# A post-norm transformer in 24 overlapped rounds: first softmax group, shifted input and last normalisation put at other places

### What does this kernel compute?

```python
def attn_layer(x, Wqkv, qs, ksc, Wo):
    q, k, v = split(x @ Wqkv)            # 16 heads of 64
    q = l2norm(q) * qs
    k = l2norm(k) * ksc
    q = q * cos * scale + rotate_half(q) * sin * scale
    k = k * cos * inv + rotate_half(k) * sin * inv
    return local_attention(q, k, v) @ Wo  # windows of 32, each looks at itself and the one before

for i in range(6):
    x = attn_layer(shift_tokens(x), ...) + x
    x = ffn_layer(shift_tokens(x), ...) + x   # layer norm, a * gelu(gate), W2
```

### What does the change do?

1. First group of scores: differences follow the maxima at once on VectorE, and the exponential comes ahead of chunk 2's copy on ScalarE. On TensorE, chunk 2 stands between the two held value windows.
2. GpSimd does the last division ahead of the third rotary sum.
3. The first head sums stand ahead of the third scores instead of behind the first value products.
4. The shifted input of a round is written by four DMAs, issued before the third swap, instead of two ScalarE copies in the layer norm.
5. The semaphores' starting credits are given by GpSimd instead of the DMA queue's engine, in both halves; round 0's value weights use four banks; round 0's first scores, maxima and differences and its held windows move into `front`.

```diff
             @block.gpsimd
             def _(pool):
+                for s in signals:
+                    pool.sem_inc(s.handle, s.per)
...
+        def weight_bank(l, j):
+
+            return ps_a[:, 1 if l else 1 - j // 2, j % 2, :]
...
             def _(sp):
-                sp.dma_start(x1, xT[:]).then_inc(x1_out, 16)
-                for s in signals:
-                    sp.sem_inc(s.handle, s.per)
...
+                def shift(r):
+                    if r >= 2:
+                        sp.wait_ge(pe_vw.handle, pe_vw.at(r - 1, 0))
+                        sp.wait_ge(pool_xs.handle, pool_xs.at(r - 2, 1))
+                    if r >= NB:
+                        sp.wait_ge(dve_ff.handle, dve_ff.at(r - NB + 1, 0))
+                    for n in range(4):
+                        rows, late = slice(32 * n, 32 * n + 32), n // 2
+                        sp.dma_start(xs[rows, r % 2, late:], xT[rows, batch_at(r, T - late)])\
+                            .then_inc(xs_in[r % 2].handle, 16)
+
                 def swaps(r):
 
                     for j in range(NQ):
                         s = j % RING
+                        if j == 2 and 0 < r < ROUNDS - 1:
+                            shift(r + 1)
...
 # gpsimd, slot
                     times_sin(rn, 3)
+                    divide(r, 3)
                     rotated(rn, 3)
-                    divide(r, 3)
...
 # tensor, front
-                    for q in range(NQUAD):
-                        norms(0, q)
+                    norms(0, 0)
+                    norms(0, 1)
+                    scores(0, 0, 0)
+                    scores(0, 0, 1)
+                    norms(0, 2)
+                    for w in range(NW - HELD, NW):
+                        weighted_values(0, w)
+                    norms(0, 3)
...
 # tensor, slot
-                    scores(r, 0, 0)
-                    scores(r, 0, 1)
-                    for w in range(NW - HELD, NW):
-                        weighted_values(r, w)
-                    chunks(2, 4)
+                    else:
+                        scores(r, 0, 0)
+                        scores(r, 0, 1)
+                        weighted_values(r, NW - 2)
+                    chunks(2, 3)
+                    if r:
+                        weighted_values(r, NW - 1)
+                    chunks(3, 4)
                     scores(r, 1, 0)
                     scores(r, 1, 1)
                     chunks(4, 6)
                     turn(r, 0)
+                    pe.wait_ge(dve_ff.handle, dve_ff.at(r, 0))
+                    head_sums(rn, 0)
                     scores(r, 2, 0)
                     scores(r, 2, 1)
                     chunks(6, 8)
                     values(r, 0)
-                    pe.wait_ge(dve_ff.handle, dve_ff.at(r, 0))
-                    head_sums(rn, 0)
                     head_sums(rn, 1)
...
 # scalar, slot
-                    for w in range(NW - HELD, NW):
-                        keep_values(r, w)
-                    chunks(2, 3)
+                    else:
+                        for w in range(NW - HELD, NW):
+                            keep_values(r, w)
                     exps(r, 0)
-                    chunks(3, 6)
+                    chunks(2, 6)
...
                     if rn + 1 < ROUNDS:
-                        shift(rn + 1)
                         high_part(rn + 1)
...
 # vector, slot
                     cos(0, 1)
-                    maxima(r, 0)
+                    if r:
+                        maxima(r, 0)
+                    if r:
+                        differences(r, 0)
                     cos(1, 2)
-                    differences(r, 0)
-                    cos(2, 3)
                     totals(r, 0)
-                    cos(3, 4)
+                    cos(2, 4)
                     maxima(r, 1)
                     differences(r, 1)
```

More of the change, by code:

```diff
@@ L770, in second_half @@
         pool_rot, pool_wqk = sig("pool_rot", 4), sig("pool_wqk", 2)
-        act_xs, pool_xs = sig("act_xs", 3), sig("pool_xs", 1)
+        xs_in = [sig("xs_in%d" % n, 16 * 4) for n in range(2)]
+        act_xs, pool_xs = sig("act_xs", 1), sig("pool_xs", 1)
         pe_qk, act_raw, act_sqr, pe_n2 = sig("pe_qk", NC), sig("act_raw", NC), sig("act_sqr", NC), sig("pe_n2", NQUAD)
@@ L792, in second_half @@
         f_out = sig("f_out", 32)
-        signals = [v for v in list(locals().values()) if isinstance(v, Signal)] + swapped
+        signals = [v for v in list(locals().values()) if isinstance(v, Signal)] + swapped + xs_in
         def rounds(front, slot, last):
@@ L861, in front @@
                 def front():
+                    shift(0)
+                    shift(1)
+                    sp.dma_start(x1, xT[:]).then_inc(x1_out, 16)
                     load_ffn(0)
@@ L885, in _ @@
             def _(pool):
+                for s in signals:
+                    pool.sem_inc(s.handle, s.per)
+                pool.sem_inc(pool_wqk.handle, pool_wqk.per)
+                pool.sem_inc(pool_rot.handle, pool_rot.per)
                 def tables(l):
@@ L903, in low_part @@
                 def low_part(r):
-                    pool.wait_ge(act_xs.handle, act_xs.at(r, 3))
+                    pool.wait_ge(act_xs.handle, act_xs.at(r, 1))
                     pool.wait_ge(pe_qk.handle, pe_qk.at(r, 0))
@@ L970, in project @@
                         pe.wait_ge(pool_wqk.handle, pool_wqk.at(r // NB, 2))
-                        pe.wait_ge(act_xs.handle, act_xs.at(r, 3))
+                        pe.wait_ge(act_xs.handle, act_xs.at(r, 1))
                         pe.wait_ge(pool_xs.handle, pool_xs.at(r, 1))
@@ L992, in value_weights @@
                         pe.wait_ge(dve_cos.handle, dve_cos.at(l * NB, NC if l else 0))
-                    if j >= 2:
+                    if j >= 2 and l:
                         pe.wait_ge(act_wvo.handle, act_wvo.at(l, j - 1))
@@ L997, in value_weights @@
                         c = 2 * g + j // 2
-                        mm = nc.tensor.matmul(ps_a[:, 1, j % 2, g * P:(g + 1) * P], wvT[half, c, :], wo[half, c, :],
+                        mm = nc.tensor.matmul(weight_bank(l, j)[:, g * P:(g + 1) * P], wvT[half, c, :], wo[half, c, :],
                                               start=g == 0, stop=g == NG - 1, skip_group_check=True)
@@ L1128, in front @@
                         value_weights(0, j)
-                    pe.wait_ge(act_wvo.handle, act_wvo.at(0, 4))
+                    pe.wait_ge(act_wvo.handle, act_wvo.at(0, 2))
                     for i in range(NC):
@@ L1151, in slot @@
                     if r == 0:
-                        pe.wait_ge(dve_qk.handle, dve_qk.at(r, NC))
+                        pe.wait_ge(dve_qk.handle, dve_qk.at(r, NC - 2))
                         chunks(0, 2)
-                    scores(r, 0, 0)
-                    scores(r, 0, 1)
-                    for w in range(NW - HELD, NW):
-                        weighted_values(r, w)
-                    chunks(2, 4)
+                    else:
[6 more added lines that the diff above has]
+                    chunks(3, 4)
                     scores(r, 1, 0)
@@ L1246, in shifted @@
                     nc.scalar.activation(dst[64:P, 1:T], xT[64:P, batch_at(r, T - 1)], ACT.Copy).then_inc(done.handle, 1)
[L1248 to L1253, removed]
                 def high_part(r):
-                    act.wait_ge(act_xs.handle, act_xs.at(r, 2))
+                    act.wait_ge(xs_in[r % 2].handle, xs_in[r % 2].at(r // 2, 16 * 4))
                     act.wait_ge(pe_qk.handle, pe_qk.at(r, 0))
@@ L1275, in keep_weights @@
                     act.wait_ge(pe_vw.handle, pe_vw.at(l * NB, 0))
-                    nc.scalar.activation(wvo[:, j, :, :].rearrange("p g n -> p (g n)"), ps_a[:, 1, j % 2, :], ACT.Copy)\
+                    nc.scalar.activation(wvo[:, j, :, :].rearrange("p g n -> p (g n)"), weight_bank(l, j), ACT.Copy)\
                         .then_inc(act_wvo.handle, 1)
@@ L1332, in front @@
                     act.wait_ge(c_ok, 4)
-                    shift(0)
                     high_part(0)
@@ L1336, in front @@
                         keep_weights(0, j)
-                    shift(1)
                     for i in range(NC):
@@ L1343, in front @@
                     inverse(0)
+                    for w in range(NW - HELD, NW):
+                        keep_values(0, w)
                 def slot(r):
@@ L1420, in _ @@
             def _(dve):
-                nc.vector.memset(xs[:, :, 0:1], 0.0).then_inc(c_ok, 1)
+                nc.vector.memset(xs[64:P, :, 0:1], 0.0).then_inc(c_ok, 1)
                 nc.vector.memset(shift_col[:], float(0.5 * LN_SHIFT * np.log(2.0))).then_inc(c_ok, 1)
@@ L1523, in front @@
                     rotated(NQ - 1)
-                    for i in range(NC):
+                    for i in range(2 * QUAD):
+                        scale(0, i)
+                    maxima(0, 0)
+                    differences(0, 0)
+                    for i in range(2 * QUAD, NC):
```

### What did one profiled run look like?

One profiled execution on the slowest core, in us unless ns is written; L12 is line 12 of the kernel. 1 busy time (PEld: TensorE's weight loads), 2 busy tenths in 40 slices (PEclk: granted clock), 3 DMA queues, 4 the chain that ended last, 5 costly groups with the idle time before them and its releaser, 6 DMA issues. The chain is left out here.

```text
span 2265.3 us, 68490 instructions
## 1 busy us (share of the span) xinstructions
PE 2004.4 (88%) x29232; PEld 1123.7 (50%) x29232; DVE 1337.6 (59%) x1930; ACT 1411.7 (62%) x2454; POOL 1194.9 (53%) x556
## 2 busy tenths in 40 slices
PE   7899999686998989989899899998988889989885
PEld 5566665232455444554445544555444554445542
DVE  1377777536566655566555665656656566566653
ACT  3366666255676666766667666666666666666643
POOL 1000000203775757757577575775757767577630
PEclk9899999788999999999999999999999999999988
DMA  3000000013233322333223332233322333223301
GB/s 113 0 2 2 1 2 1 0 51 72 57 95 76 93 50 58 95 77 86 56 59 96 76 86 55 60 95 76 86 53 63 95 77 81 53 67 77 76 2 38
DMA packets 49071, 133.53 MB, mean 59 GB/s; under 512 B 15316, under 2 KB 18688, under 8 KB 46976
## 3 DMA queue, kind: packets, MB, share of 16 engines
q1 hardware_dynamic: 48768, 129.15, 23.1%
HBM read 26.34 MB, written 2.10 MB: 13 GB/s over the span
## 5 line engine op out<-in xcount | busy, mean ns | idle before, releaser
L913 POOL TENSOR_TENSOR part<-part,rot 128x1024 f32<-128x1024 f32 x192 | 457.0, 2380 | 395.2 <-DMA part<-raw 395.2
L920 POOL TENSOR_TENSOR qk<-part,qk 128x1024 f32<-128x1024 f32 x184 | 438.4, 2383 | 9.0
L1010 PE MATMUL ps_b<-wvo,xs 128*32 128x512 f32 x3072 | 385.0, 601 | 12.5 <-ACT vw L1290 9.1
L1431 DVE TENSOR_TENSOR qk<-ps_a,rot 128x512 f32<-128x512 f32 x384 | 259.1, 685 | 147.6 <-ACT raw L1268 99.6
L1268 ACT ACTIVATE raw<-ps_a 128x512 f32<-128x512 f32 x384 | 225.4, 587 | 173.3 <-PE ps_a L976 169.8
L1290 ACT ACTIVATE vw<-ps_b 128x512 f32<-128x512 f32 x384 | 223.4, 594 | 162.4 <-PE ps_b L1010 161.8
L926 POOL TENSOR_TENSOR prob<-prob,sinv 128x1024 f32<-128x1024 f32 x96 | 183.8, 1914 | 168.2 <-DVE sinv L1479 168.1
L1271 ACT ACTIVATE sqr<-raw 128x512 f32<-128x512 f32 x384 | 242.3, 631 | 36.4 <-ACT raw L1268 1.5
L976 PE MATMUL ps_a<-xs_hi,wqk_hi 128*128 128x512 f32 x384 | 176.4, 459 | 43.2 <-DVE qk L1431 39.9
L1079 PE MATMUL ps_o<-vw,probT 128*32 128x128 f32 x5952 | 195.3, 279 | 14.4 <-ACT probT L1300 9.7
L1079 PEld LDWEIGHTS ps_o<-vw,probT 128*32 128x32 f32 x5952 | 168.7, 112 | 70.4 <-ACT probT L1300 51.7
(11 more groups left out here) (182 smaller groups left out, 3410.0 us busy)
## 6 DMA issues: line engine op xcount, KB each, us to landing
part<-raw SPq DMA_DIRECT2D x768, 128.0 KB, 2.3
w_load<-in_b_wqk SPq DMA_DIRECT2D x6, 1024.0 KB, 5.1
rot<-in_b_rot SPq DMA_DIRECT2D x6, 1024.0 KB, 4.9
w_load<-in_b_wvT SPq DMA_DIRECT2D x6, 512.0 KB, 3.6
w_load<-in_b_wo SPq DMA_DIRECT2D x6, 512.0 KB, 4.5
w<-in_b_w SPq DMA_DIRECT2D x6, 342.0 KB, 3.0
w<-in_b_w SPq DMA_DIRECT2D x6, 171.0 KB
a_up<-in_x SPq DMA_DIRECT2D x4, 256.0 KB, 4.1
```

The costliest lines, as they stand in the source:

```text
L913: nc.gpsimd.tensor_tensor(part[:, s, :, :], part[:, s, :, :], rot[:, side, 1:2, :].broadcast_to([P, 2, T]), ALU.mult).then_inc(pool_sin.ha ...
L920: nc.gpsimd.tensor_tensor(qk[:, c:c + 2, WIN:], part[:, s, :, :], qk[:, c:c + 2, WIN:], ALU.add)\
L1010: mm = nc.tensor.matmul(ps_b[32 * j:32 * j + 32, w % 2, :], xs[:, r % 2, w * WIN:(w + 1) * WIN], wvo[:, j, :, :].rearrange("p g n -> p (g ...
L1431: nc.vector.tensor_tensor(qk[:, ORDER[i], WIN:], ps_a[:, 1, i % 2, :], rot[:, side, 0, :], ALU.mult)\
```

### What were the times without the change?

| | |
|---|---|
| time, median of 3 runs | 2265.81 us (2263.5 to 2271.12) |
| profiled execution: time, span | 2267.07 us, 2265.3 us |
| TensorE (PE) busy | 2004.4 us, 88% |
| VectorE (DVE) busy | 1337.6 us, 59% |
| ScalarE (ACT) busy | 1411.7 us, 62% |
| GpSimd (POOL) busy | 1194.9 us, 53% |
| granted TensorE clock, mean | 0.965 of full speed |
| two layer-norm table loads one round apart (1179.34 and 1248.71) | 69.37 us |

### What was expected?

One chain between TensorE, VectorE, ScalarE and GpSimd was taken to bound each of 23 rounds. 2.5 us a round, 57 us, plus 6 us at the seam, cut to three quarters, 47 us, gave 2219 us, range 2195 to 2248.

### Faster or slower?

New time over old: 0.9727, so faster.

The changed kernel took 2205.24 us (median of 4 runs, 2204.2 to 2205.57) against 2266.4 us (median of 4 runs, 2263.5 to 2271.12) for the kernel before: a ratio of 0.9727, with a 95% interval of 0.971 to 0.9744, or 61 us less. The forecast was 2219 us, with a range of 2195 to 2248.

What follows compares the result with a forecast made beforehand.

Steps and rivals of the forecast that it cites:

- The last division: Last normalisation of a round: dividing before GpSimd's third rotary sum starts the transpose and all behind it about 1.35 us earlier.
- The copies taken from ScalarE: Layer norm: without two ScalarE copies, 1.25 us together, ahead of it, the logarithm comes about 0.9 us earlier each round.
- The round's start: Start of a round: earlier differences and exponential, with head sums in idle time before chunk 5, bring 0.3 us.
- The seam between the halves: Between the halves, TensorE waits 4.11 and 4.90 us; GpSimd credits, two more banks and scores among norms may save 6 us.
- I take three quarters of it: Whole sum: some is lost to the next wait in line, so three quarters is taken, 47 us, giving 2219 us.
- The way to slower: Round's start: exponential delays chunks 4 and 5 by 1.8 us, later scores eat the gain; plus 0.8 us a round, 2284 us; slower 0.08.

### Why was the prediction right, and where its sizes were off?

The kernel became 61 us faster, 2266.4 to 2205.24 us. Some 55 us of it come from three waits that got shorter in each of 23 rounds, on a chain that TensorE waits for at each step and that has next to no slack behind it. The main cause is the order of GpSimd's work at the last softmax group: the last division now goes ahead of the third rotary sum. Put into the kernel before by itself it brought 29 us, and taken out of the changed kernel it cost 22 us. The rest, 7 us with an interval of 2 to 12, comes from outside the rounds.

- **The last division: right on the chain, wrong on what it costs GpSimd.** The prediction said that reciprocals which are ready wait for GpSimd's third rotary sum, and that 1.35 us a round come free. The division started 1.71 us after the reciprocal before and 0.34 us after, 1.37 us less, and the transpose's wait fell from 1.71 to 0.36 us. The division's operands were complete, and its engine was busy with something that nobody waited for yet. The Trainium skill (Trainium Architecture — The Big Picture, Inside one NeuronCore) says that each engine has its own instruction stream and meets the others through semaphores only; by that, the order within a stream is a cost of its own, and the trace agrees with 1.37 us. The prediction also said that the readers of the rotary sums don't feel the move. In 18 of the 23 rounds that holds. In the five rounds ahead of a new layer it does not: GpSimd stands still for 1.04 us until the reciprocal comes, and the new layer's weights, which it splits at the end of its round, are ready 31.4 us after the reciprocal instead of 30.5, where TensorE now waits for them.

- **The copies taken from ScalarE: right at their place, two thirds of the price.** It said 0.9 us a round, since two copies stood ahead of a logarithm whose input was ready. The gap from the variance's start to the logarithm's fell from 2.08 to 1.16 us, which is that 0.92. With the copies alone put back the kernel lost 13 us, not the 20 us that 0.9 us over 22 rounds would be, and the mean length of a round grew by 0.67 us: the five rounds ahead of a new layer, which in the changed kernel wait 1.0 us for the split, then wait only 0.12 to 0.16 us. The DMAs that took over delay nothing: the markers ahead of the layer norm are within 0.05 us with and without them. They land 2.0 us after issue (median of 96, from 1.9 to 3.8), more than 30 us before ScalarE reads them. The Trainium skill (DMA: Bandwidth & Descriptors, Anatomy of one DMA — SWDGE (gpsimd) path) gives, for DMAs that GpSimd issues, a fixed cost of about 2.0 us beside the time of the data. These are issued by the DMA queue's engine, and the trace shows about the same, 2.0 us in all for 64 KB.

- **The round's start: this term was mis-sized.** The prediction gave it and the head sums 0.3 us a round; the last reciprocal is 0.57 us earlier. It foresaw the shape (an exponential held by the value window, the projection of chunk 4 waiting for VectorE, head sums in idle time), but counted as a loss what was only a wait moved: chunks 3 and 4 wait 0.43 and 0.74 us, and chunk 5 no longer its 1.23 us. With the old start put back alone the third scores came 0.56 us later and the kernel lost 17 us (0.57 us a round, 13 us, by its trace). With the head sums put back alone it lost 4 us or none, so the start, not the head sums, is the piece.

- **The seam between the halves: 6 us said, by another way if at all.** With everything in the rounds undone the kernel was 7 us faster than before, with an interval of 2 to 12. The two waits of 4.11 and 4.90 us that the term rested on are still there, at 3.99 and 4.96 us. What the trace shows in their place lies mostly at the start of the program: ScalarE's first copy no longer waits for the credits of the DMA queue's engine and starts at 5.61 instead of 11.21 us. Of these 5.6 us, 1.5 us are left where the second half's first product starts (489.14 us before, 487.59 after), and 3.5 us in the kernel with all four pieces of the rounds put back (485.62). From that product to the first division of round 0 it is 73.7 us before and 71.8 after, 1.8 us less. The scores among the norms are 6.2 us earlier at the second group, but GpSimd's first division stands behind a product that waits for a swap of the next round. That the sum of 6 us is near 7 is luck, and which part brings how much was not tried.

- **"I take three quarters of it": the step that failed.** The full sum was 57 us for the rounds and 6 us for the seam, 63 us; the measured gain is 61. The prediction took a quarter off for "the next wait in line", with no row behind it, and ended 14 us too high, at 2219 us. A next wait does exist, but it is small and sits in one place: ahead of each new layer the projection needs the weights that GpSimd splits, and the split ended 2.2 us ahead of it before and 0.1 us ahead now. Five rounds lose 1.0 us each, 5 us in all. The trace before gives it: behind the reciprocal the chain gets shorter by 1.37 and 0.92 us, and GpSimd, free 1 us ahead of the reciprocals, ends the split about 0.9 us later. That is 3.2 us against a room of 2.1 us, the 2.2 us less the 0.1 us that the projection starts behind the split. That the full sum is within 2 us of the measured gain is luck in part: the start was sized too low by about 0.25 us a round, 6 us, and the five rounds were left out.

- **The way to slower: half of it came about.** It said that chunks 4 and 5 would be late by 1.8 us, and the second scores and the division with them. Chunk 4 is 1.4 us later in the round shown and the second scores are 0.76 us later by the medians, but chunk 5 is not late (9.75 and 9.76 us after the table load), and the first division is 0.55 us earlier. The third scores are 0.44 us later, with 1 us of head sums ahead of them that used to come behind, so the chain is 0.56 us earlier.

### What carries over to other kernels?

Where two engines hand work to each other, look in each engine's order for an instruction whose result is needed soon and that stands behind one whose result is needed late: the sign is a producer that ended well before its reader starts, with the reader's engine busy between. Such a swap pays on the chain in full, but it isn't free if the engine then stands still for the early operand: all its later work moves back by that (here 0.9 us), so read how much room each of its later readers has. When the terms of a sum come from waits on one chain that repeats every round, don't take a share off for unknown losses; look for the places where the repetition breaks (here the rounds ahead of a new layer) and read how much room is left there.

### What did the runs show of the hardware that was not expected?

The same instructions don't take the same time in every round. Within one execution of the kernel before, the last reciprocal came between 32.4 and 36.3 us after the round's first table load, in rounds whose work up to there is the same. In the latest of them TensorE stood still for 1.56 us within the stream of small score matmuls, with no releaser seen, and the granted clock of that stretch was 0.95 instead of 1.00. Here are the score matmuls of the kernel before over the whole span (the idle time is summed over both TensorE queues):

```profile
L1046 PE MATMUL ps_a<-qk x12288: 212/216/312, 554.1 to 2208.6; 64*32 64x64 f32 x199
its engine sat idle before it (us, times) until:
  issue: 26.4, 31
```

It is 18.5 us in 20 places in the changed kernel, so a few us of the 61 may be less of this rather than the change itself. What causes it was not tried. It sets how finely two traces can be compared: with all four pieces undone the rounds have the order of the kernel before, and the mean length was 70.51 us against 70.74, so differences of 0.2 us in a round mean nothing here.
